# One quarter of the shared expert ahead of the routed experts, and three sets of row buffers for the combination

## The diff under test

- The first of the shared expert's four quarters is computed for all 2,048 tokens between and behind the router's matmuls (early_up, early_down). Its weights get a buffer of their own (wq). ScalarE does relu and square and copies the result to four buffers (part), and GpSimd adds it to x1 in SBUF (add_part). The store of X1 comes behind that addition, and behind the store of XN2.
- The tail's rounds hold three quarters, with the up matmuls of the next quarter ahead of the down matmuls of this one. Their weights lie in buffers 3, 4 and 5.
- The rows gathered from Y have three sets of six buffers.
- There are 127 slots; slot j uses weight buffer (j + 4) % 8. The first eight slots' weight loads are interleaved with the additions and with the wait for the X1 store.
- CT and DT come before W_OUT and have a semaphore of their own. All three come behind 14 casts; 11 casts follow, then wq, which waits for mm_y, and the last 7 casts.

```diff
--- before.py
+++ after.py
@@ -164,16 +164,20 @@
     al.free("x")
 
     t.w = nc.alloc_sbuf_tensor_at("w", [128, NBUF * WROW], BF16, offset=x0).ap()
-    t.yg = [nc.alloc_sbuf_tensor_at(f"yg{j}", [128, D], F32, offset=x0 + 4096 * (20 + j)).ap()
-            for j in range(12)]
+    t.yg = [nc.alloc_sbuf_tensor_at(f"yg{j}", [128, D], F32, offset=x0 + 4096 * (j if j < 12 else j + 12)).ap()
+            for j in range(18)]
     t.xn2 = nc.alloc_sbuf_tensor_at("xn2", [128, 16, D], BF16, offset=x0 + 65536).ap()
     t.xn2T = nc.alloc_sbuf_tensor_at("xn2T", [128, 8, T_LOC], BF16, offset=229248 - 32768).ap()
     al = SbufAlloc(nc, base=x0 + NBUF * 16384, limit=229248 - 32768)
     t.xg = [al.take(f"xg{j}", [128, D], BF16) for j in range(2)]
     al.take("gap", [128, 16], F32)
...
+    t.wq = nc.alloc_sbuf_tensor_at("wq", [128, WROW], BF16, offset=161664).ap()
+    t.part = [nc.alloc_sbuf_tensor_at(f"part{j}", [128, D], F32,
+                                      offset=x0 + 7 * 16384 + 4096 * j).ap() for j in range(4)]
...
-
-NSLOT = 128
+        "ldx1a", "ldx1b", "ldx1c", "yga", "ygb", "ygc", "cmb", "fin", "out"))
+
+NSLOT = 127
...
-    ps_slot = PS[:, 3072:3072 + 256]
+    ps_slot = PS[:, 1280:1280 + 256]
     ps_oh = PS[:, 3584:3584 + 128]
-    shbuf = (0, 1, 2, 3)
+    shbuf = (None, 3, 4, 5)
     shup = lambda q, hk, c: t.w[:, shbuf[q] * WROW + hk * 512 + c:shbuf[q] * WROW + hk * 512 + c + 128]
     shdn = lambda q, ki, nh: t.w[:, shbuf[q] * WROW + 4096 + ki * 1024 + nh * 512:
                                  shbuf[q] * WROW + 4096 + ki * 1024 + nh * 512 + 512]
@@ -473,7 +477,7 @@
                                       t.xnT[:, hk, tc * 512:(tc + 1) * 512],
                                       start=(hk == 0), stop=(hk == 7))
                     mm.then_inc(s.mm_gate, 1)
-            e.wait_ge(s.ld_wout, 48)
+            e.wait_ge(s.ld_cd, 32)
...
+            e.wait_ge(s.ld_wout, 16)
             project(0)
...
             logits_by_token(3)
 
+            def early_up(tb):
+
+                if tb == 0:
+                    e.wait_ge(s.ld_q, 32)
+                    e.wait_ge(s.tr, 80)
+                for mi in range(4):
+                    if tb and mi % 2 == 0:
+                        e.wait_ge(s.erl, 2 * tb - 1 + mi // 2)
+                    for hk in range(8):
+                        mm = e.matmul(PS[:, mi * 256:(mi + 1) * 256],
+                                      t.wq[:, hk * 512 + mi * 128:hk * 512 + mi * 128 + 128],
+                                      t.xn2T[:, hk, tb * 256:(tb + 1) * 256],
+                                      start=(hk == 0), stop=(hk == 7))
+                    if mi % 2:
+                        mm.then_inc(s.mm_eu, 1)
+
+            def early_down(tb):
+                e.wait_ge(s.esq, 2 * (tb + 1))
+                for mt in range(2):
+                    for nh in range(2):
+                        n = tb * 4 + mt * 2 + nh
+                        if n == 0:
+                            e.wait_ge(s.x1, 16)
+                        if n >= 3:
+                            e.wait_ge(s.ecp, n - 2)
+                        for ki in range(4):
+                            mm = e.matmul(bank(4 + n % 3), t.s1[tb % 2][:, ki, mt * 128:(mt + 1) * 128],
+                                          t.wq[:, 4096 + ki * 1024 + nh * 512:
+                                               4096 + ki * 1024 + nh * 512 + 512],
+                                          start=(ki == 0), stop=(ki == 3))
+                        mm.then_inc(s.mm_ed, 1)
+
+            early_up(0)
+            early_up(1)
+            early_down(0)
+            early_up(2)
+            early_down(1)
+
             e.wait_ge(s.selb, 1)
             for tt in range(16):
                 mm = e.matmul(ps_cnt, t.ones, t.selb[:, tt, :], start=(tt == 0), stop=(tt == 15))
@@ -563,6 +606,8 @@
                               t.selb[:, tt:tt + 1, :].to_broadcast([128, 15 - tt, NEXP]),
                               start=False, stop=(tt == 14))
             mm.then_inc(s.mm_rank, 1)
+            early_up(3)
+            early_down(2)
 
             e.wait_ge(s.diag, 1)
             e.matmul(ps_slot, t.ones, flat3(t.diag), start=True, stop=True).then_inc(s.mm_slot, 1)
@@ -574,6 +619,14 @@
                     mm = e.matmul(ps_oh, o[:, 0:128], o[:, 128:256],
                                   start=(tt == 0 and k == 0), stop=(tt == 15 and k == 5))
                 mm.then_inc(s.mm_oh, 1)
+                if tt in (1, 5, 9):
+                    early_up(4 + tt // 4)
+                if tt in (3, 7, 11):
+                    early_down(3 + tt // 4)
+
+            early_up(7)
+            early_down(6)
+            early_down(7)
 
             xg_sem = (s.xg0, s.xg1, s.xg2)
             wu_sem = (s.wu0, s.wu1, s.wu2, s.wu3, s.wu4, s.wu5, s.wu6, s.wu7)
@@ -652,7 +705,7 @@
             shc = (s.shc0, s.shc1, s.shc2, s.shc3)
 
             def shared_up(tb, q):
-                n = tb * 4 + q
+                n = tb * 3 + q - 1
                 e.wait_ge(shc[q], 32)
                 if n < 2:
                     e.wait_ge(s.relu, NSLOT)
@@ -661,28 +714,30 @@
                     e.wait_ge(s.srelu, n - 1)
                 for mi in range(4):
                     for hk in range(8):
-                        mm = e.matmul(ps_up[q % 2][:, mi, :], shup(q, hk, mi * 128),
+                        mm = e.matmul(ps_up[n % 2][:, mi, :], shup(q, hk, mi * 128),
                                       t.xn2T[:, hk, tb * 256:(tb + 1) * 256],
                                       start=(hk == 0), stop=(hk == 7))
                 mm.then_inc(s.mm_s, 1)
 
-            for tb in range(8):
-                for qp in (0, 2):
-                    for q in (qp, qp + 1):
-                        shared_up(tb, q)
-                    for q in (qp, qp + 1):
-                        e.wait_ge(s.ssq, tb * 4 + q + 1)
-                        if q == 0:
-                            e.wait_ge(s.yev, NSLOT) if tb == 0 else e.wait_ge(s.fin, 2 * tb)
-                        for ki in range(4):
-                            for mt in range(2):
-                                for nh in range(2):
-                                    mm = e.matmul(ps_acc[:, mt, nh * 512:(nh + 1) * 512],
-                                                  t.s1[q % 2][:, ki, mt * 128:(mt + 1) * 128],
-                                                  shdn(q, ki, nh),
-                                                  start=(q == 0 and ki == 0),
-                                                  stop=(q == 3 and ki == 3))
-                        mm.then_inc(s.mm_sdn, 1)
+            def shared_down(tb, q):
+                n = tb * 3 + q - 1
+                e.wait_ge(s.ssq, n + 1)
+                if q == 1:
+                    e.wait_ge(s.yev, NSLOT) if tb == 0 else e.wait_ge(s.fin, 2 * tb)
+                for ki in range(4):
+                    for mt in range(2):
+                        for nh in range(2):
+                            mm = e.matmul(ps_acc[:, mt, nh * 512:(nh + 1) * 512],
+                                          t.s1[n % 2][:, ki, mt * 128:(mt + 1) * 128],
+                                          shdn(q, ki, nh), start=(q == 1 and ki == 0),
+                                          stop=(q == 3 and ki == 3))
+                mm.then_inc(s.mm_sdn, 1)
+
+            shared_up(0, 1)
+            for n in range(24):
+                if n < 23:
+                    shared_up((n + 1) // 3, (n + 1) % 3 + 1)
+                shared_down(n // 3, n % 3 + 1)
 
 
         def act(e):
...
             e.wait_ge(s.mm_sc, 4)
             e.activation(out=t.scores.rearrange("p a b -> p (a b)"), in_=bank(3),
                          func=AF.Sigmoid, bias=0.0, scale=1.0).then_inc(s.scores, 1)
+
+            def early_hidden(tb):
+
+                a = t.s1[tb % 2]
+                if tb >= 2:
+                    e.wait_ge(s.mm_ed, 4 * (tb - 1))
+                for i in range(2):
+                    e.wait_ge(s.mm_eu, 2 * tb + i + 1)
+                    e.activation(out=flat(a[:, 2 * i:2 * i + 2, :]), in_=bank(i), func=AF.Relu,
+                                 bias=0.0, scale=1.0).then_inc(s.erl, 1)
+                for i in range(2):
+                    e.wait_ge(s.erl, 2 * tb + i + 1)
+                    e.activation(out=flat(a[:, 2 * i:2 * i + 2, :]), in_=flat(a[:, 2 * i:2 * i + 2, :]),
+                                 func=AF.Square, bias=0.0, scale=1.0).then_inc(s.esq, 1)
+
+            def early_copies(tb):
+                for mt in range(2):
+                    tt = 2 * tb + mt
+                    if tt >= 4:
+                        e.wait_ge(s.xe, tt - 3)
+                    for nh in range(2):
+                        n = tb * 4 + mt * 2 + nh
+                        e.wait_ge(s.mm_ed, n + 1)
+                        copy(t.part[tt % 4][:, nh * 512:(nh + 1) * 512],
+                             bank(4 + n % 3)).then_inc(s.ecp, 1)
+
+            early_hidden(0)
```

(135 more changed lines are left out.)

## What the kernel has to compute

```python
x = x + attn(layernorm(x))              # x1, float32, [tokens, 1024]
h = layernorm(x)                        # xn2
# router: sigmoid(h @ gate_w.T), 4 of 8 groups, then 6 of 32 experts per token, weights scaled to 2.5
moe    = sum over the 6 chosen experts e of  w_e * (relu(h @ up_w[e].T) ** 2) @ down_w[e].T     # inner size 512
shared = (relu(h @ shared_up_w.T) ** 2) @ shared_down_w.T                                       # inner size 2048
out = x + moe + shared
```

## Baseline

| What | Value |
|---|---|
| time, median of 3 runs | 1514.27 us (1491.9 to 1517.73) |
| the profiled execution's own time | 1507.78 us |
| its span on the slowest core (of 1453.4 to 1506.2 us) | 1506.2 us |
| PE busy | 1150.2 us (76%) |
| DVE busy | 637.7 us (42%) |
| ACT busy | 439.7 us (29%) |
| POOL busy | 523.6 us (35%) |
| DMA | 302.25 MB, mean 201 GB/s |

### Its profile

How to read it: one execution, slowest core, us unless ns; L and a number is a source line. 1 busy time by engine, 2 the same in 40 slices (tenths; PEclk the granted TensorE clock), 3 DMA queues, 4 the chain that set the end, 5 groups by cost and what they waited for, 6 DMA issues and landing times.

```text
span 1506.2 us, 22989 instructions; the slowest of 8 cores (1453.4 to 1506.2 us)
## 1 busy us (share of the span) xinstructions
PE 1150.2 (76%) x7109; PEld 628.2 (42%) x7109; DVE 637.7 (42%) x1096; ACT 439.7 (29%) x624; POOL 523.6 (35%) x542
## 2 busy tenths in 40 slices
PE   2668679469852388888888888787888863999987
PEld 1424444224431244444444444443444432566655
DVE  3561356047428933323323323222233311677567
ACT  2635004202440034333433434433334410111111
POOL 6000002000003145555555555555555403454431
PEclk9976759779975589999899989999998987999999
DMA  9999999999995169999999999999952399788875
GB/s 143 262 118 106 106 110 108 133 108 107 191 207 151 38 192 251 270 242 252 233 238 250 270 245 243 256 233 269 269 152 93 103 218 280 252 282 309 288 252 198
DMA packets 117597, 302.25 MB, mean 201 GB/s; under 512 B 40022, under 2 KB 42086, under 8 KB 108272
## 3 DMA queue, kind: packets, MB, share of 16 engines
q0 software_dynamic: 87344, 195.36, 67.0%
q1 hardware_dynamic: 30144, 105.42, 20.1%
HBM read 609.07 MB, written 121.63 MB: 485 GB/s over the span
## 4 chain that ended last, share of the span: by engine, by line
PE 47%; DMA 15%; DVE 10%; another core or an unknown queue 9%; issue 9%; ACT 7%; POOL 3%; DVEq 0%; ACTq 0%; POOLq 0%; SPq 0%
PE PS L613 15%; DMA xg<-XN,idx 11%; PE PS L680 5%; PE PS L664 5%; PE PS L501 4%; PE PS L472 4%; DMA Y<-y 2%; DVE y L1152 2%; PE PS L588 2%; DMA yg<-Y,posi 1%; DVE oh L1093 1%; PE PS L484 1%; PE PS L313 1%; PE PS L435 1%
## 5 line engine op out<-in xcount | busy, mean ns | idle before, releaser
L613 PE MATMUL PS<-w,ht 128*128 x1024 | 265.8, 406 | 48.4 <-ACT ht L692 44.0
L1132 DVE COPY y<-PS 128x1024 f32<-128x1024 f32 x128 | 156.7, 1225 | 254.5 <-PE PS L613 184.8
L613 PE MATMUL PS<-w,xt 128*128 x1024 | 252.7, 391 | 1.3 <-issue 0.3
L1264 POOL DMA_INDIRECT w<-WUB,widx x128 | 127.4, 995 | 289.9 <-DMA XN<-xn 157.2
L692 ACT ACTIVATE xt<-PS 128x1024 bf16<-128x1024 bf16 x128 | 130.8, 1022 | 167.7 <-issue 82.2
L1281 POOL DMA_INDIRECT xg<-XN,idx x128 | 128.4, 1003 | 128.3 <-PE PS L613 37.9
L613 PEld LDWEIGHTS PS<-w,ht 128*128 128x128 bf16 x1024 | 102.0, 102 | 156.1 <-issue 78.1
L1323 POOL DMA_INDIRECT yg<-Y,posi x96 | 103.5, 1078 | 163.7 <-DVE y L1152 109.8
L1273 POOL DMA_INDIRECT w<-WDN,widx x128 | 126.9, 992 | 84.3 <-PE PS L613 44.1
L1138 DVE TENSOR_TENSOR hr<-hr 128x512 bf16<-128x512 bf16 x128 | 54.4, 425 | 225.1 <-ACT hr L803 180.1
L613 PEld LDWEIGHTS PS<-w,xt 128*128 128x128 bf16 x1024 | 98.8, 101 | 100.2 <-issue 17.0
(11 more groups left out here) (209 smaller groups left out, 1139.0 us busy)
## 6 DMA issues: line engine op xcount, KB each, us to landing
Y<-y SPq DMA_DIRECT2D x128, 512.0 KB
WUB<-WUP POOLq DMA_DIRECT2D x32, 1024.0 KB, 137.2
x<-X SPq DMA_DIRECT2D x4, 2048.0 KB, 35.8
X<-x SPq DMA_DIRECT2D x4, 2048.0 KB, 34.5
y<-X SPq DMA_DIRECT2D x16, 512.0 KB
OUT<-y SPq DMA_DIRECT2D x16, 512.0 KB
xpq<-XPREV POOLq DMA_DIRECT2D x4, 1024.0 KB, 30.6
XN<-xn SPq DMA_DIRECT2D x4, 1024.0 KB, 29.0
```

Source lines behind the costliest of these rows:

```text
L613: mm = e.matmul(out, lhsT, rhs, start=start, stop=stop)
L1132: e.tensor_copy(out=t.y[j % 3], in_=ps_d[j % 2]).then_inc(s.yev, 1)
L1264: e.indirect_dma_start(out=t.w[:, at:at + WROW // 2], out_offset=None, in_=WUB, in_offset=bass.IndirectOffsetOnAxis(ap=t.widx[:, j:j + 1], ...
```

## Forecast, written ahead of the run

Transfers were taken to bound the tail's rounds after the change. Slots beginning earlier 13, one slot fewer 6 and the tail 28 made 47 us off 1514 us, about 1464 us, 8 times in 10 between 1430 and 1496.

## Measured

Slower: a run takes 2.0% more time than it did.

| | before | after |
|---|---|---|
| time, median of 5 runs | 1491.9 us (1486.13 to 1517.73) | 1525.19 us (1518.59 to 1576.82) |
| ratio after / before | | 1.0201, 95% interval 1.0129 to 1.0272 |

The kernel became slower by 2.0%, some 30 us. 1464 us with a range of 1430 to 1496 us was forecast. In some executions of a kernel the cores of one die take longer than those of the other; the ratios leave these executions out, and both kernels are read on core 6, whose die was not slowed: 1464.2 us before, 1490.9 us after.

What follows compares the result with a forecast made beforehand.

Steps and rivals of the forecast that it cites:

- The start of the sum: Whole kernel: 47 us were taken off a time before of 1514 us, giving about 1464 us.
- The wait for the output weights: Ahead of the router: TensorE's 31.1 us wait should nearly go, and the router start about 25 us earlier.
- The moved matmuls: Router: with additions and X1 store charged 12 us, so slots begin some 13 us earlier; 56 us leave the tail.
- late X1 store: First expert slots: the store runs into them, within the 12 us charge; at worst it stalls slots 4 to 7.
- The new order of casts and weights: Ahead of the router: five fewer casts and two tables before W_OUT, so the router starts about 25 us earlier.
- One slot fewer: Expert slots: one slot fewer gives 728/128 = 5.7 us, entered in the sum as 6.
- The tail: Tail rounds: transfers bound them at about 25 us each, saving 3 to 4 us a round, 28 us in all.
- The third set of six buffers: Tail gathers: lets transfers run closer to full, for 3 to 4 us a round, 28 us in all.
- The counter-case: Whole kernel: late expert indices, stalled slots 4 to 7, gathers at 296 GB/s; about 1500 us.

## Looking back

### Why the prediction was wrong

**The outcome and its main cause.** The changed kernel is slower by 2.0% (1.0129 to 1.0272). The main cause is the sixteen additions of [128, 1024] float32 that GpSimd makes to bring the early quarter into x1. Each takes 2.34 us, and VectorE, which carries the router, is held at its compares and its two-input products until the addition ends. With the same matmuls, but without the additions and with X1 stored at once, the kernel took 0.9927 of the time before (0.9850 to 1.0004); with the additions put back, their results not used, and X1 still stored at once it took 1.0184 (1.0020 to 1.0349). The second cause is that the tail gave back nothing: a quarter of its matmuls was gone, but VectorE's new order put waits in their place. With that order mended alone the kernel took 1.0064 (0.9991 to 1.0137), some 20 us less than the change, and with both causes out 0.9822 (0.9669 to 0.9975); these kernels, the one without additions, the one with their results not used and the one with both causes out, leave the early quarter out of the output.

**The start of the sum.** The forecast took 47 us off 1514 us, the median of three runs; the median of five is 1491.9 us. Against the 33 us lost by the medians it misses by 80 us; that 1464 us lies only 61 us from the measured 1525 is luck, from the high start.

**The wait for the output weights: right in kind, sized from the wrong core.** The prediction took 31.1 us from the slowest core's chain and expected the router about 25 us earlier. The wait went, but on core 6 it had been 10.64 us, and its scores come 8 us earlier. On core 3, from which the 31.1 us came, the scores came 36 us earlier. But the time follows the slowest core of all eight, so the cores with a shorter wait limit what is saved.

**The moved matmuls: right that they fit, for the wrong bill.** The prediction charged 12 us for the moved matmuls, GpSimd's additions and the late X1 store together, and expected the slots 13 us earlier. They came 28 us later on core 6 (first slot 529 us, was 501), so with scores 8 us earlier the bill was 36 us there, and about 60 us at the ninth slot. The matmuls cost 7 us of it up to the list of rows: without the early quarter the list stood at 477.2 us, with its matmuls but no additions at 484.2, in the full change at 506.9 (medians of the 8 cores). This is the step that failed: the additions were counted as entries in GpSimd's queue, ahead of its loads, not as a stop of VectorE. From the scores to the list of rows core 6 took 68.4 us before and 95.8 us after: VectorE was busy for 80.1 us instead of 63.1, with as many instructions, and waited 10.6 us for TensorE, where it had not waited before. With the matmuls but no additions it was busy for 62.4 us and waited 4.9. Single one-hot instructions of 0.24 us took up to 2.38 us, and one product of 0.69 us took 7.49 us beside three additions of 6.94 us together. The Trainium skill, page "SBUF — State Buffer", section "SBUF: two separate sides", says that VectorE and GpSimd share one pair of ports as an exclusive lock for a whole instruction, when VectorE reads two SBUF inputs or runs in a two-port mode. The trace agrees: the length of a held instruction is the length of the additions, sixteen one-input MAX8 beside additions kept their 1.57 us, and the rival reading, that TensorE's blocks held VectorE up, would leave the longest one-hot instruction at 2.38 us when only the additions go; it fell to 0.34 us.

**What else hung on it.** Behind the list of rows VectorE waited 11.05 us for the last early matmuls, so that it could clear a buffer, and then its last router steps ended at 543.4 us instead of 505.2. The first slot's square waits for those steps in VectorE's order, and with it the second slot (549 us, was 511). The early matmuls ended late for the same reason: in TensorE's order they stand behind those for the lists of rows, and TensorE waited 27.1 us for VectorE's one-hot rows (13.4 us without additions). The last result was copied at 520.3 us, against 497.5 without additions. The four buffers that an addition frees held nothing up: in the trace ScalarE, which fills them, never waits for an addition. How much of the loss behind the list of rows is VectorE held and how much the loads queued behind additions on GpSimd was not separated by a run. The late X1 store, which the prediction feared, added a few us in sum: stored early, the ninth slot came at 588 us against 592. Of the 51 us that core 6 was behind at the ninth slot, 28 were left at the last one.

**The new order of casts and weights: a cost that was put at nothing.** The prediction took from it only that the router starts earlier. But the last of the 32 casts of the up weights landed later, and the first weight load waits for it. On core 6 that cast landed at 446.8 us before and at 464.4 us after; with the early quarter left out and X1 stored at once it landed at 483.5 us, and the first load started at 484.6 us instead of 452.2. There the list of rows was ready 10 us earlier than before the change (479.8 us, was 489.8), and the ninth slot still came 16 us later (556.5, was 540.6). How much of this is the casts, and what another order would give, was not tried.

**One slot fewer: not measured alone.** The 5.7 us allowed for it are the mean of 128 slots. From the ninth to the last it took 631 us before and 607 us after, with one slot fewer; how much of the 24 us is the slot and how much the transfers catching up was not tried.

**The tail: the limit named was not the one that bound.** The prediction let transfers bound a round of 28 us before and 25 us after, 28 us in all. Before, TensorE bound it: 169.24 us of matmuls in a window of 170. After, a round took 29.4 us (29.1 to 29.8 on four cores) at 291 GB/s and a DMA share of 0.89, with every engine idle part of the time. The second step that failed is that it added up busy times per engine and left out the order between them. In the kernel before, the last quarter's square stood ahead of the round's second weighted addition, and its down matmuls ran beside that addition; in the change it stands behind, and VectorE waited for them 45.9 us in eight rounds (1.6 us before). With the square ahead again that fell to 2.9 us and the round to 26.2 us; with five row buffers instead of three it fell to 25.9 us, although VectorE still waited 37.8 us for the down matmuls: what went there were the 17.7 us for the rows of X1. Both waits lie in one loop, and either edit breaks it. In both the DMA share rises to 0.98 or 0.99 at 323 to 325 GB/s, so the forecast of about 25 us a round by transfers was near the limit that comes next, which the change never reached.

**The third set of six buffers: no sign of use.** VectorE waited for gathered rows at the start of the tail only, on core 6 for 35.9 us before and 41.6 us after, two times each; within the rounds it did not wait for them. A kernel with two sets and the rest of the change was not run.

**The counter-case** had the indices late and a gain of almost nothing, 1500 us. It named the late lists of rows and left the tail a gain of a few us. It lacked a cause that makes the router itself slower, and 1500 us was still 25 us too low.

### What to carry to other kernels

Work moved into another stage brings helpers with it, and each must be priced on the engine that carries that stage: here GpSimd's additions of SBUF tensors were paid for by VectorE. A new order of loads is priced by what comes last in it, too. When matmuls leave a loop, write down one round of the engine that closes it, with its waits, before and after: if a result is now asked for behind the work that used to cover it, the saved matmuls come back as a wait. And read a wait that is to be removed on several cores before it goes into a sum.

### What the runs showed of the hardware

- A GpSimd addition of two [128, 1024] float32 tensors took 2.34 us (2328 to 2368 ns), and VectorE instructions of 0.24 to 0.69 us that met it lasted until its end or up to 0.6 us longer: 2.38 us beside one, 7.49 us beside three in a row (6.94 us). This holds for a one-input compare from bfloat16 to float16 as for a float32 product of two tensors, and for a one-input conversion from float32 to int32 (1.75 us instead of 0.23). It does not hold for MAX8 from float32: 170 to 180 ns each beside additions, 170 to 182 without. The Trainium skill, page "SBUF — State Buffer", section "SBUF: two separate sides", calls it a lock and not a split of bandwidth, and these lengths agree.
- With more work for TensorE in the router its granted clock was higher: on core 6 from 430 to 460 us it was 0.50 before and 0.72 after the change, and from 430 to 490 us it was 0.91 in the kernel with the moved matmuls and no additions. The 0.50 is the lower of the two levels, 1.2 GHz:

```profile
430.00:460.00 30.00, 7.57 (x56) 4.89 (x57) 26.68 (x169) 0.00 (x0) 6.07 (x6) 0.50 0.80 174
```

```profile
430.00:490.00 60.00, 46.58 (x365) 32.23 (x363) 49.48 (x246) 21.99 (x40) 0.00 (x0) 0.91 0.87 138
```

The first is the kernel before, the second that with no additions, both on core 6: PE busy 7.57 of 30 us against 46.58 of 60. The moved matmuls thus ran mostly at the full clock of 2.4 GHz, which is a likely reason why they cost so little.
